# Wide attention: row maxima carried into the query tile by two small transfers through DRAM, with interleaved query tiles

**Trace summary.** How to read it: one execution, slowest core, us unless ns; L and a number is a source line. 1 busy time by engine, 2 the same in 40 slices (tenths; PEclk the granted TensorE clock), 3 DMA queues, 4 the chain that set the end, 5 groups by cost and what they waited for, 6 DMA issues and landing times. The chain is left out here.

```text
span 3032.2 us, 44686 instructions
## 1 busy us (share of the span) xinstructions
PE 2578.5 (85%) x16776; PEld 1491.4 (49%) x16776; DVE 1865.0 (62%) x3651; ACT 1309.5 (43%) x2520; POOL 441.4 (15%) x1166
## 2 busy tenths in 40 slices
PE   5768898889989578884885999999999999999667
PEld 4335666666666233443444455555555555555344
DVE  3645555555554578874774666666666666666544
ACT  0213444444445135553432454555555555555434
POOL 0212333333334212221000000000000000000000
PEclk9999999999999569996996899999999999999879
DMA  0370220222200123200000000000000000000000
GB/s 30 127 151 1 50 50 10 41 50 50 50 1 1 39 42 41 35 1 25 1 1 8 1 1 1 1 1 1 1 1 1 1 1 1 1 1 1 1 18 13
DMA packets 25405, 64.64 MB, mean 21 GB/s; under 512 B 12905, under 2 KB 13868, under 8 KB 20044
## 3 DMA queue, kind: packets, MB, share of 16 engines
q1 hardware_dynamic: 25196, 61.79, 10.4%
HBM read 30.13 MB, written 9.44 MB: 13 GB/s over the span
## 5 line engine op out<-in xcount | busy, mean ns | idle before, releaser
L1128 DVE TENSOR_REDUCE wide_part<-psum 128x1 f32<-128x512 f32 x1024 | 657.3, 683 | 106.3 <-PE psum L1111 101.0
L429 ACT ACTIVATE wide_probs<-psum 128x512 f32<-128x512 f32 x1024 | 528.8, 604 | 401.3 <-PE psum L1123 373.5
L396 PE MATMUL psum<-wide_probs,X 128*64 128x512 f32 x2048 | 495.8, 605 | 0.0
L955 DVE TENSOR_REDUCE relative_part<-psum 128x1 f32<-128x512 f32 x360 | 233.1, 686 | 246.8 <-PE psum L931 147.6
L1111 PE MATMUL psum<-XH,wide_QH 64*128 64x512 f32 x1024 | 242.2, 465 | 28.8 <-DVE wide_part L1128 28.1
L396 PEld LDWEIGHTS psum<-wide_probs,X 128*64 128x64 f32 x2048 | 124.3, 136 | 230.5 <-issue 148.8
L526 POOL TENSOR_TENSOR H<-H,wide_scaled 128x256 f32<-128x256 f32 x64 | 46.9, 733 | 1185.1 <-DVE wide_scaled L471 1185.1
L1119 PE MATMUL psum<-wide_QH,XH 64*128 64x512 f32 x512 | 201.9, 394 | 0.0
L1118 PE MATMUL psum<-wide_QH,XH 64*128 64x512 f32 x512 | 201.6, 394 | 0.0
L1122 PE MATMUL psum<-wide_QH,XL 64*128 64x512 f32 x512 | 201.3, 393 | 0.0
L1123 PE MATMUL psum<-wide_QH,XL 64*128 64x512 f32 x512 | 201.2, 393 | 0.0
(11 more groups left out here) (308 smaller groups left out, 5238.6 us busy)
## 6 DMA issues: line engine op xcount, KB each, us to landing
rel_L<-turned SPq DMA_DIRECT2D x32, 512.0 KB, 12.1
turned<-rconst_staged SPq DMA_DIRECT2D x32, 256.0 KB, 2.4
rel_Q<-rel_R SPq DMA_DIRECT2D x48, 128.0 KB, 5.5
rel_K<-rel_R SPq DMA_DIRECT2D x48, 128.0 KB, 5.9
causal_Q<-turned SPq DMA_DIRECT2D x42, 128.0 KB, 5.3
causal_K<-turned SPq DMA_DIRECT2D x18, 128.0 KB, 5.9
ids<-tokens_dram SPq DMA_DIRECT2D x1, 2048.0 KB
rconst_turn<-rel_turn_dram SPq DMA_DIRECT2D x1, 2048.0 KB, 10.2
```

Of the source, the lines that this page charges most:

```text
L396: last = nc.tensor.matmul(m.bank(O_BANK)[g * W:(g + 1) * W, seen:], ops.values_of(i.g, i.y * GROUP + r), probs[(i.cycle * GROUP + r) % AHE ...
L429: nc.scalar.activation(probs[n % AHEAD][:, seen:], m.bank(S0 + n % SBANKS)[:, seen:], ACT.Exp).then_inc(exp_done, 1)
L955: return nc.vector.tensor_reduce(out, bank, axis=AX.X, op=ALU.max)
L1128: ops.maximum = lambda i, r, bank, out: nc.vector.tensor_reduce(out, bank, axis=AX.X, op=ALU.max)
```

**Old kernel.**

- time before, median of 3: 3036.48 us (3031.85 to 3037.06)
- the profiled execution: time, span: 3033.9 us, 3032.2 us
- TensorE products / weight loads, busy: 2578.5 us (85%) / 1491.4 us (49%)
- VectorE / ScalarE / GpSimd, busy: 1865.0 us (62%) / 1309.5 us (43%) / 441.4 us (15%)
- granted TensorE clock, mean over the span: 0.937

**Computes.**

```python
def _L1_attn_ref(v, WQ, WK, WV, Wout, bout):
    SCALE = 1.0 / np.sqrt(HID_C / HEADS).astype(np.float32)
    B, S, C = v.shape
    H = HEADS
    q = (v @ WQ).reshape(B, S, H, C)
    k = (v @ WK).reshape(B, S, H, C)
    val = (v @ WV).reshape(B, S, H, C)
    scores = jnp.einsum('bshc,bthc->bsth', q, k) * SCALE
    A = jax.nn.softmax(scores, axis=2)
    u = jnp.einsum('bsth,bthc->bshc', A, val).reshape(B, S, H * C)
    return u @ Wout + bout
```

**Change tried.** For wide attention alone, `turn` and `place` leave the list. VectorE rounds the 128x4 negated maxima into a tile `narrow`; SyncE writes it to a scratch row of 512 floats in DRAM, waits for that, and reads the scratch row twice, into rows 0 and 64 of the query tile. In DRAM the order is partition first, so tile t of a chunk now has to hold the queries t, t + 4, t + 8, ...: the maximum products take their weights from every fourth column of the query tile. The first scores of a chunk wait for the two reads in place of the addition. The other two attentions keep the products.

```diff
-def plan(heads, causal, relative, projected):
+def plan(heads, causal, relative, projected, bounced):
...
-            if due and due[now] and (projected or kind != "prep"):
+            if due and due[now] and (projected or kind != "prep") and not (bounced and kind == "turn"):
                 items += [step(kind, due), step(follow, due)]
...
+        narrow = [m.sbuf(f"{tag}_narrow{k}", [P, QT], F32R, c_) for k in range(2)]
...
+        if ops.bounced:
+            @block.sync
+            def _(sp):
+                for i in items:
+                    if i.kind == "rows":
+                        scratch = ops.bounced[i.u % 2]
+                        sp.wait_ge(maxima_ready, i.u + 1)
+                        if i.u >= 2:
+                            sp.wait_ge(row_in, 32 * (i.u - 1))
+                        sp.dma_start(scratch.rearrange("(p t) -> p t", t=QT), narrow[i.u % 2][:].bitcast(F32)).then_inc(bounce, 16)
+                        sp.wait_ge(bounce, 16 * (i.u + 1))
+                        for row in ops.rows(i):
+                            sp.dma_start(row.bitcast(F32), scratch.rearrange("(o n) -> o n", o=1)).then_inc(row_in, 16)
...
-                if i.kind in ("scores", "aux_scores") and i.first:
+                if i.kind in ("scores", "aux_scores") and i.first and ops.bounced:
+                    pe.wait_ge(row_in, 32 * (i.u + 1))
+                elif i.kind in ("scores", "aux_scores") and i.first:
                     slot_done(pe, turned[i.u])
...
+                    if ops.bounced:
+                        if i.u >= 2:
+                            dve.wait_ge(bounce, 16 * (i.u - 1))
+                        nc.vector.tensor_copy(narrow[i.u % 2][:], top[:]).then_inc(maxima_ready, 1)
+                        continue
                     nc.vector.tensor_copy(max_cols[:, :, 0:ROWS_M:D], bcast(top[:], [P, QT, 2], 2)).then_inc(maxima_ready, 1)
...
-                at = (i.c * QT + i.x + r) * P
-                last.append(nc.tensor.matmul(bank, q[:, at:at + P], k[:, first:first + BANK], start=True, stop=True))
+                own = slice(i.c * CHUNK + i.x + r, (i.c + 1) * CHUNK, QT)
+                last.append(nc.tensor.matmul(bank, q[:, own], k[:, first:first + BANK], start=True, stop=True))
...
-        ops.place = lambda i: QH[i.g % 2][0:ROWS_M, chunk(i)]
+        ops.bounced = [nc.dram_tensor(f"maxima{k}", [CHUNK], F32).ap() for k in range(2)]
+        ops.rows = lambda i: [QH[i.g % 2][row:row + 1, chunk(i)] for row in (0, D)]
```

More of the change, by code:

```diff
@@ L302, in plan @@
             i.n, scores = scores, scores + 2
-            assert ("place", i.u) in of
+            assert ("rows" if bounced else "place", i.u) in of
             masked += 2 if i.diagonal else 1 if i.corner else 0
@@ L311, in plan @@
         of[i.kind, i.u] = i
-    return items, [of["turn", u].n for u in range(heads * CHUNKS)]
+    return items, [] if bounced else [of["turn", u].n for u in range(heads * CHUNKS)]
 def attend(m, tag, heads, W, prepare, probs, dst, causal=False, relative=False):
@@ L327, in attend @@
         maxima = m.sbuf(tag + "_maxima", [P, QT * ROWS_M], F32R, c_)
+        narrow = [m.sbuf(f"{tag}_narrow{k}", [P, QT], F32R, c_) for k in range(2)]
         scaled = [m.sbuf(f"{tag}_scaled{k}", [P, QT * D], F32, c_) for k in range(2)]
         aside = [m.sbuf(f"{tag}_aside{k}", [P, 2 * P], F32, c_) for k in range(4)] if relative else None
-        names = ("score_ready slot_ready exp_done masked chosen out_ready outT_done maxima_ready row_step recip_step cleared "
+        names = ("score_ready slot_ready exp_done masked chosen out_ready outT_done maxima_ready row_step recip_step bounce row_in cleared "
                  "added").split()
-        (score_ready, slot_ready, exp_done, masked, chosen, out_ready, outT_done, maxima_ready, row_step, recip_step, cleared,
+        (score_ready, slot_ready, exp_done, masked, chosen, out_ready, outT_done, maxima_ready, row_step, recip_step, bounce, row_in, cleared,
          added) = (m.sem(f"{tag}_{n}") for n in names)
@@ L335, in attend @@
         ops = prepare(m, tag, c_)
-        items, turned = plan(heads, causal, relative, ops.projected)
+        items, turned = plan(heads, causal, relative, ops.projected, ops.bounced)
         block = c_.enter_context(nc.Block())
@@ L534 @@
 class Operands:
-    projected, load, constants = False, None, ()
+    projected, load, constants, bounced = False, None, (), None
 def causal_constants(m, a, Y, R, Vall, QS, KS, C, mask, q_in, k_in):
```

**After the run.** The edit hardly moved the run time (+0.33%).

The changed kernel took 3046.49 us, the median of 8 executions (3040.22 to 3052.25), against 3036.77 us before (8 executions, 3031.85 to 3040.06). The ratio is 1.0033, with a 95% interval of 1.002 to 1.0045: slower by about 10 us. The profiled execution took 3046.92 us with a span of 3045.1 us, at the same mean granted clock of 0.937.

What follows compares the result with a forecast made beforehand. TensorE was taken to bound wide attention; sparing 26 us of identity products, with transfers hidden and stepped loads free, gave 3036.5 - 26 = 3010.5 us. The forecast was 3012 us, range 3004 to 3060.

Steps and rivals of the forecast that it cites:

- That TensorE sets the time: In a 400 us stretch inside wide attention, TensorE is busy for 393.8 us, VectorE for 268, so only TensorE's work counts.
- The 26 us of the identity products: Wide attention: removing the four identity products per query chunk saves about 0.40 us on the path, 64 x 0.40 = 26 us.
- The transfers are hidden: Three small transfers per chunk take an estimated 4 to 6 us; first scores using them come over 10 us later.
- If it costs nothing: Maximum products' weight loads at a step of four floats cost nothing extra, giving 3036.5 - 26 = 3010.5 us.
- The other side: Stepped loads of maximum products take half as long again (0.28 us): 36 us over 256 key steps, net +10, about 3046; slower 0.38.

**Why the prediction was wrong.**

The main cause of the 10 us: the interleaved query tiles make TensorE load the weights of the maximum products (whose row maximum VectorE takes) at a step of 16 bytes, and such a load takes about 306 ns in place of 183. Kept apart, the two halves of the change go opposite ways. Stepping the loads alone, with the identity products kept, made the kernel slower by 1.06% (3070 us). Carrying the maxima by transfers with contiguous tiles made it faster by 0.49% (3022 us), and with tiles stepped by two floats, whose loads take 192 ns, by 0.72% (3016 us).

- **That TensorE sets the time: right.** In a stretch of 400 us inside wide attention it is busy for 393.8 us before and 396.4 us after, at a granted clock of 1.00.
- **The 26 us of the identity products, which turned the maxima into a row: right, about 1 us large.** They took 0.39 us for each of the 64 chunks, 25 us. With tiles stepped by two floats, which spares them at almost no price, the kernel gained 22 us by the ratio (15 to 29); 25 us less 256 x 0.01 us for the slightly slower loads is 22 us.
- **The transfers are hidden: right.** In the change the two reads are issued 1.4 to 2.5 us after the first transfer in the six chunks from 2000 to 2100 us, and no product waits for them. It holds by a margin, not by rule: with contiguous tiles the first transfer writes single floats, the reads were issued 8.0 to 9.8 us after it, and the first scores of some chunks waited for them.
- **"If it costs nothing": this step failed.** The price of a stepped load was left at zero in the likeliest case, although no row showed one, and although the prediction itself had found that nothing hides one of the two loads of a key step, so that any longer load counts there in full. The load took 123 ns more, and the distance to the next products grew by the same 0.123 us: 31.5 us over 256 key steps. The forecast of 3012 us rests on that zero alone.
- **The other side, 3046 us with a chance of 0.38 for slower: right in its mechanism, and near the measured 3046.5 us partly by luck.** It put a stepped load at 0.28 us, 0.09 us more where nothing hides it and 0.05 us where the scores ahead of it do, 36 us in all. The trace has 0.31 us, 0.12 us more where nothing hides it, and next to nothing behind the scores, 31.5 us in all. Two errors of opposite sign so left a sum 4.5 us too large. Less 25 us this leaves about +7 us; the pace of the chunks gives +8 us, and the times give +10 us (6 to 14 by the interval).

The Trainium skill states in "SBUF — State Buffer", section "Door 1: The DMA port swizzle (why `[64,N]` ≈ `[32,N]`)", that SBUF has lines of 16 bytes and that at least two accesses to a line are needed to hide its latency. These loads agree: with four floats used of each line 183 ns, with two 192 ns, with one 306 ns. The same paragraph says that one can step by four floats for free; at that step the loads here took 306 ns, and the measurement decides. No run here shows what the memory does inside.

**What to carry to other kernels.**

When a layout is changed to make a transfer convenient, price the new access pattern on the engine that sets the time, not only on the transfer. Look for the place where nothing hides a weight load: here, behind products that use all rows of the array, the load starts together with its own product, and a load longer by 0.123 us cost 0.123 us. The same longer load behind products that use half of the rows each cost next to nothing. If the profile has no row for an access pattern that the sum depends on, do not take zero as its likeliest price; one run of the pattern alone settles it. A smaller step can keep the gain: at two floats a load took 192 ns here.

**What the runs showed of the hardware.**

- Loads of 128 columns of fp32r weights at the full clock: 183 ns contiguous, 192 ns at a step of two floats, 306 ns at a step of four.
- The longer load behind the scores cost nothing: at 2112.11 us it starts 0.23 us ahead of its products and lasts 0.31, and the value products, which use all rows, still start 0.33 us after these. In the 62 of 248 key steps where the maximum products waited for VectorE first, they start 0.12 us later after them than before the change, but the maximum products themselves start 0.12 us sooner after the scores.
- A 2 KB transfer from 128 partitions to DRAM landed after 1.4 us (median) in pieces of 16 bytes and after 3.0 us in pieces of 8 bytes; in single floats what waited for it started 8.0 to 9.8 us after its issue in the five chunks from 2010 to 2095 us.
